# AdaLN attention and mixture of experts: normalisations moved from ScalarE to GpSimd, extras of the steps placed anew, first expert weights copied by VectorE

**Profiler page.** How to read it: one execution, slowest core, us unless ns; L and a number is a source line. 1 busy time by engine, 2 the same in 40 slices (tenths; PEclk the granted TensorE clock), 3 DMA queues, 4 the chain that set the end, 5 groups by cost and what they waited for, 6 DMA issues and landing times.

```text
span 609.3 us, 16330 instructions
## 1 busy us (share of the span) xinstructions
PE 555.7 (91%) x5145; PEld 415.9 (68%) x5146; DVE 469.8 (77%) x1592; ACT 407.6 (67%) x716; POOL 243.1 (40%) x328
## 2 busy tenths in 40 slices
PE   5589999999999999999998997999989999999930
PEld 2244556666567566565665546999989999999930
DVE  5889778889899898998988755687966666666636
ACT  5316778888878878788777676687645565656512
POOL 6301301041642824517435145366654333333326
PEclk9556999999999999999999797999989999999975
DMA  4441567732242333323332011112422111111148
GB/s 124 137 134 53 153 194 185 210 95 89 77 120 74 99 106 90 108 81 108 103 93 65 2 40 30 42 41 64 121 78 61 45 51 45 44 52 47 38 145 285
DMA packets 61510, 56.80 MB, mean 93 GB/s; under 512 B 11156, under 2 KB 55572, under 8 KB 61444
## 3 DMA queue, kind: packets, MB, share of 16 engines
q1 hardware_dynamic: 56548, 44.88, 26.2%
q0 software_dynamic: 4320, 8.99, 4.6%
q10 hardware_dynamic: 576, 2.10, 0.9%
HBM read 36.92 MB, written 18.45 MB: 91 GB/s over the span
## 4 chain that ended last, share of the span: by engine, by line
PE 76%; DVE 9%; DMA 4%; issue 4%; POOL 3%; ACT 2%; SPq 1%; POOLq 0%; ACTq 0%; DVEq 0%
PE psN L955 20%; PE psO L564 11%; PE psO L966 10%; PE psN L530 7%; PE psT L545 6%; PE psN L532 4%; PE psT L547 4%; DVE negm L1401 2%; PE psM L572 2%; DVE st L1338 1%; PE psM L590 1%; PE psT L945 1%; PE psM L638 1%; PE psM L595 1%; PE psM L600 1%
## 5 line engine op out<-in xcount | busy, mean ns | idle before, releaser
L1401 DVE TENSOR_REDUCE negm<-psN 128x1 f32<-128x512 f32 (+3 forms) x352 | 209.7, 632 | 32.0 <-PE psN L532 31.3
L1083 ACT ACTIVATE probs<-psT 128x512 f32<-128x512 f32 x320 | 180.2, 595 | 43.8 <-PE psT L547 40.3
L955 PE MATMUL psN<-probs 128*128 128x128 f32 x1136 | 141.8, 279 | 3.0 <-ACT probs L1276 2.9
L955 PEld LDWEIGHTS psN<-probs 128*128 128x128 f32 x1136 | 135.7, 196 | 3.4 <-issue 3.4
L2141 POOL DMA_INDIRECT expert_out<-kst_all,dest x71 | 69.1, 974 | 104.6 <-DVE kst_all L1909 102.6
L530 PE MATMUL psN<-kst_all,qst_all 74*128 74x256 bf16 (+2 forms) x384 | 103.3, 289 | 2.4 <-DMA kst_all<-k_parts_dram 1.1
L545 PE MATMUL psT<-qst_all,kst_all 74*128 74x256 bf16 (+2 forms) x384 | 100.7, 280 | 3.0 <-DMA qst_all<-mrow 2.3
L564 PE MATMUL psO<-probs,vaug 128*32 128x512 f32 (+3 forms) x1024 | 94.5, 447 | 0.1
L532 PE MATMUL psN<-kst_all,qst_all 117*128 117x128 bf16 x512 | 93.7, 228 | 0.3
L1276 ACT ACTIVATE probs<-gu_w 128x1024 f32 x71 | 74.9, 1056 | 25.1 <-PE psN L955 23.9
L547 PE MATMUL psT<-qst_all,kst_all 117*128 117x128 bf16 x512 | 86.1, 222 | 0.0
(11 more groups left out here) (239 smaller groups left out, 723.5 us busy)
## 6 DMA issues: line engine op xcount, KB each, us to landing
qst_all<-q_parts_dram SPq DMA_DIRECT2D x96, 96.0 KB
kst_all<-k_parts_dram SPq DMA_DIRECT2D x96, 96.0 KB
kst_all<-dispatched SPq DMA_DIRECT2D x71, 66.0 KB
q_parts_dram<-qparts SPq DMA_DIRECT2D x24, 128.0 KB, 2.4
k_parts_dram<-kparts SPq DMA_DIRECT2D x24, 128.0 KB, 1.8
xall<-in_x SPq DMA_DIRECT2D x8, 256.0 KB, 3.5
gu_w<-in_gateT SPq DMA_DIRECT2D x4, 512.0 KB, 5.1
gu_w<-in_upT SPq DMA_DIRECT2D x4, 512.0 KB, 4.9
```

The source lines that it names most:

```text
L955: mm = pe.matmul(bank[par][:, c * P:(c + 1) * P], ew[par][:, half, c * P:(c + 1) * P], xgT[par], start=True, stop=True)
L1083: nc.scalar.activation(probs[:, g % 2, 512 * u:512 * (u + 1)], psT[:, u % TBANKS, :], ACT.Exp, scale=SOFTMAX_SCALE).then_inc(exp_done, 1)
L1401: nc.vector.tensor_reduce(dst, src, axis=AX.X, op=ALU.max, negate=True).then_inc(nat_done, 1)
```

**Timings so far.**

| what | before |
|---|---|
| time, median of 3 runs | 606.82 us |
| profiled execution: its time, its span | 611.05 us, 609.3 us |
| PE, PEld busy over the span | 555.7 us (91%), 415.9 us (68%) |
| DVE, ACT, POOL busy over the span | 469.8 us (77%), 407.6 us (67%), 243.1 us (40%) |
| 180 to 220 us (attention), busy | PE 39.94, DVE 36.02, ACT 33.49, POOL 18.41 us of 40 |
| 340 to 380 us (change of stage), busy | PE 34.51, DVE 23.89, ACT 28.30, POOL 16.90 us of 40 |
| 460 to 580 us (experts), busy | PE 120.00, DVE 81.79, ACT 70.70, POOL 42.12 us of 120 |
| granted TensorE clock, share of full | 1.00 at 60 to 300 us, 0.94 at 300 to 340, 0.89 at 340 to 380 |

**Computes.**

```python
h = _layernorm(x) * (1 + ca) + sa                    # x: 8 batches x 512 tokens x 128
q, k, v = h @ Wq.T, h @ Wk.T * scale, h @ Wv.T       # 16 heads of 8, causal softmax
ln = _layernorm(attention(q, k, v)) * gamma + beta
x = x + ga * (ln @ Wo.T)
h = _layernorm(x) * (1 + cb) + sb
bids = sigmoid(h @ conf_w.T + conf_b) * wealth       # 8 experts, the 2 highest bids win
y_e = (silu(h @ gate_w[e].T) * (h @ up_w[e].T)) @ down_w[e].T      # 512 hidden
x = x + gb * sum over the 2 experts of softmax(top bids)[e] * y_e
```

**Modification.** The twelve tile normalisations of each batch from the third on (four tiles of x, of the attention output and of the sum) leave ScalarE's program, where they were `activation` with scale and bias, and become `tensor_scalar` (multiply, add) on GpSimd; for the first two batches x is normalised by VectorE as before. GpSimd's step is written anew. On TensorE, VectorE and ScalarE the extras of the steps (parts of `values`, turns, `keep_...`, `route` pieces, `gate_out`, `max_high` and `max_low`) get other places between the same units. After the last step VectorE copies the weights of the first expert tile, and ScalarE loads the SiLU table before its last `keep_values`. The core of the diff:

```diff
             def gate_up(i, u):
                 j, par = U * i + u, u % 2
                 pe.wait_ge(xgT_ready, j + 1)
-                pe.wait_ge(ew_ready, j + 1)
+                if isinstance(i, int) and j == 0:
+                    pe.wait_ge(ew_first, 1)
+                else:
+                    pe.wait_ge(ew_ready, j)
                 if not (isinstance(i, int) and j < 2):
...
-            def h_norm(b, tiles=range(TB)):
-
-                if 0 in tiles:
-                    act.wait_ge(rsr_ready, b + 1)
-                    if has_earlier(b):
-                        act.wait_ge(h2_ready, b)
-                for n in tiles:
-                    last = nc.scalar.activation(xn2[:, n, :], xall[:, b, n, :], ACT.Identity, scale=rstd2[:, n:n + 1],
-                                                bias=shift2[:, n:n + 1])
-                if TB - 1 in tiles:
-                    last.then_inc(xr_ready, 1)
-
-            def x_norm(b, tiles):
-
-                if 0 in tiles:
-                    if isinstance(b, int) and b == 2:
-                        act.wait_ge(sx_ready, 1)
-                    act.wait_ge(xT_full, b)
-                for n in tiles:
-                    last = nc.scalar.activation(xn[:, n, :], xall[:, b, n, :], ACT.Identity,
-                                                scale=rstd[:, bass.ds(b, 1), n], bias=shiftX[:, bass.ds(b, 1), n])
-                if TB - 1 in tiles:
-                    last.then_inc(xn_ready, 1)
-
-            def o_norm(b, tiles=range(TB)):
-
-                if 0 in tiles:
-                    act.wait_ge(rso_ready, b + 1)
-                    if has_earlier(b):
-                        act.wait_ge(lnT_full, b)
-                for n in tiles:
-                    last = nc.scalar.activation(onn[:, n, :], on[:, n, :], ACT.Identity, scale=rstdO[:, n:n + 1],
-                                                bias=shiftO[:, n:n + 1])
-                if TB - 1 in tiles:
-                    last.then_inc(onn_ready, 1)
-
...
             all_steps(step)
-            h_norm(B - 2, (2, 3))
+            nc.scalar.preload_act_table(ACT.Silu)
             keep_values(B - 1, 3)
             L = B - 1
 
             def between(j):
 
-                if j == 2:
-                    o_norm(L)
                 if j == 3:
                     keep_attn(L)
                     keep_h(L - 1)
                 if j == 6:
                     keep_z(L - 1)
-                if j == 7:
-                    h_norm(L)
                 if j == 9:
                     keep_h(L)
                 if j == 10:
                         keep_weights(*at(i, u + 1))
                     silu(i, u)
 
-            nc.scalar.preload_act_table(ACT.Silu)
             act.wait_ge(ew_in, 16 * 12)
             act.wait_ge(tiles_ready, 1)
             act.wait_ge(pv_done, TB * (STEPS - 1))
-            keep_weights(0, 0)
             for j in range(N1):
...
+                    if b == B - 1:
+                        first_weights()
+
+            def first_weights():
+
+                dve.wait_ge(ew_in, 16 * 12)
+                dve.wait_ge(pv_done, TB * (STEPS - 1))
+                e = dve.value_load(tile_w_i[0:1, 0:1], min_val=0, max_val=NX - 1)
+                V.tensor_copy(ew[0].rearrange("p k f -> p (k f)"),
+                              gu_w[:, bass.ds(e, 1)].rearrange("p o k f -> p (o k f)")).then_inc(ew_first, 1)
 
...
+            def norm(src, rs, sh, dst, done):
+
+                for n in range(TB):
+                    last = gp.tensor_scalar(dst[:, n, :], src[:, n, :], rs(n), sh(n), ALU.mult, ALU.add)
+                last.then_inc(done, 1)
+
+            def x_norm(b):
+                if b == 2:
+                    pool.wait_ge(sx_ready, 1)
+                pool.wait_ge(xT_full, b)
+                norm(xall[:, b], lambda n: rstd[:, b, n:n + 1], lambda n: shiftX[:, b, n:n + 1], xn, xn_ready)
+
+            def o_norm(b):
+                pool.wait_ge(rso_ready, b + 1)
+                if has_earlier(b):
+                    pool.wait_ge(lnT_full, b)
+                norm(on, lambda n: rstdO[:, n:n + 1], lambda n: shiftO[:, n:n + 1], onn, onn_ready)
+
+            def h_norm(b):
+                pool.wait_ge(rsr_ready, b + 1)
+                if has_earlier(b):
+                    pool.wait_ge(h2_ready, b)
+                norm(xall[:, b], lambda n: rstd2[:, n:n + 1], lambda n: shift2[:, n:n + 1], xn2, xr_ready)
+
...
             def step(b, g):
-                if g == 0 and has_batch(b - 2):
-                    h_scale(b - 2)
-                if g == 0 and has_batch(b + 1) and has_earlier(b):
-                    low(b + 1, qres, qparts, q_mid, q_parts)
-                if g == 0 and has_batch(b - 2):
-                    h_shift(b - 2)
-                if g == 1 and has_batch(b - 1):
-                    o_inv(b - 1)
-                scatter_step(b, g, 0)
-                if g == 3 and has_batch(b - 1):
-                    h_inv(b - 1)
-                if g == 1 and has_batch(b - 2):
-                    count(b - 2)
-                scatter_step(b, g, 1)
-                scatter_step(b, g, 2)
-                if g == 0 and has_batch(b + 1):
-                    low(b + 1, kres, kparts, k_mid, k_parts)
-                scatter_step(b, g, 3)
-                if isinstance(b, int) and (b, g) == (0, 1):
-                    x_inv(slice(2, B), 3)
-                    x_shift(slice(2, B))
-                if g == 2 and has_batch(b - 1):
-                    add_attn(b - 1)
+                if g == 0:
+                    if has_batch(b - 2):
+                        h_scale(b - 2)
+                        h_shift(b - 2)
+                    if has_batch(b + 1) and has_earlier(b):
+                        low(b + 1, qres, qparts, q_mid, q_parts)
+                    if has_batch(b + 1):
+                        low(b + 1, kres, kparts, k_mid, k_parts)
+                elif g == 1:
+                    if has_batch(b - 1):
+                        o_inv(b - 1)
+                    if has_batch(b - 2):
+                        count(b - 2)
+                    if has_batch(b - 1):
+                        o_norm(b - 1)
+                    if b == 0:
+                        x_inv(slice(2, B), 3)
+                        x_shift(slice(2, B))
+                elif g == 2:
+                    scatter_step(b, g, 0)
+                    scatter_step(b, g, 1)
+                    scatter_step(b, g, 2)
+                    scatter_step(b, g, 3)
+                    if has_batch(b - 1):
+                        add_attn(b - 1)
+                elif g == 3:
+                    if has_batch(b + 2):
+                        x_norm(b + 2)
+                    scatter_step(b, g, 0)
+                    if has_batch(b - 1):
+                        h_inv(b - 1)
+                    scatter_step(b, g, 1)
+                    scatter_step(b, g, 2)
+                    if has_batch(b - 1):
+                        h_norm(b - 1)
+                    scatter_step(b, g, 3)
 
             x_inv(slice(0, 1), 1)
             pool.wait_ge(rs_ready, 1)
             h_scale(L - 1)
             o_inv(L)
             h_shift(L - 1)
+            o_norm(L)
 
             def ahead(j):
 
                 if j == 5:
                     h_inv(L)
                 if j == 6:
+                    h_norm(L)
                     h_scale(L)
                     h_shift(L)
```

One of the placements on TensorE (step g = 0; those of the other steps and engines are of the same kind):

```diff
                 if g == 0:
                     if there(b, g, 2):
                         nat(*step_at(b, g, 2), 0)
+                    if there(b, g, -1):
+                        values(*step_at(b, g, -1), 1)
                     scores(b, g, 0)
                     if there(b, g, 2):
                         nat(*step_at(b, g, 2), 1)
                     scores(b, g, 1)
-                    if there(b, g, -1):
-                        values(*step_at(b, g, -1), 1)
                     if there(b, g, 2):
                         nat(*step_at(b, g, 2), 2)
-                    scores(b, g, 2)
                     if there(b, g, -2):
                         turn_values(*step_at(b, g, -2))
+                    scores(b, g, 2)
                     if there(b, g, 2):
                         nat(*step_at(b, g, 2), 3)
                     scores(b, g, 3)
-                    if there(b, g, 2):
-                        nat(*step_at(b, g, 2), 4)
                     if there(b, g, -1):
                         values(*step_at(b, g, -1), 2)
+                    if there(b, g, 2):
+                        nat(*step_at(b, g, 2), 4)
                     if there(b, g, 1):
                         turn_max(*step_at(b, g, 1))
                     scores(b, g, 4)
...
```

More of the change, by code:

```diff
@@ L682, in step @@
                     scores(b, g, 3)
+                    if there(b, g, -1):
+                        values(*step_at(b, g, -1), 2)
                     if there(b, g, 2):
                         nat(*step_at(b, g, 2), 4)
-                    if there(b, g, -1):
```

(93 more changed lines are left out.)

77 lines of the change are left out of this document (16 added, 61 removed).

**Predicted.** The prediction took all three large engines as nearly full in attention and TensorE as full in the expert stage. It summed 4 us for attention and 4 for the change of stage, 8 off 606.8: 599.0 us, range 592.5 to 606.0.

**After the run.** Run time went up by 3.3%.

The changed kernel takes 628.96 us (median of 10 runs, 627.62 to 630.91) against 607.87 us for the kernel before beside it: 1.033 times as long, 95% interval 1.0297 to 1.0364. The profiled execution took 629.37 us with a span of 627.4 us.

What follows compares the result with a forecast made beforehand.

Steps and rivals of the forecast that it cites:

- ScalarE's relief gives back 4 us: Attention stage: taking twelve normalised tiles per batch off ScalarE returns part of TensorE's 17.8 us of waits, 4 us in all.
- GpSimd stays below full, and o, h and x reach their transposes in time: Attention stage: the tiles add 4 to 6 us per batch on GpSimd, busy 18.4 of 40 us, without late deliveries.
- The change of stage gives 4 us: Between attention and experts: VectorE's weight copy and the earlier table load start expert matmuls near 366.5 instead of 371.09; 4 us counted.
- The expert stage shifts unchanged: Expert stage, TensorE busy 120 of 120 us: it starts earlier and keeps its length.
- The strongest way to the other side: Attention: GpSimd tiles of about 1 us delay scatters and k's low part, eight batches stall 1.5 us each, 611 us; slower 0.13.

**Why the prediction was wrong.**

The forecast was 599.0 us, 8 us faster; the kernel became 21 us slower.

**Main cause.** Attention became 24 us longer, by two things that were each shown by itself. First, GpSimd's queue: with the normalisations alone moved to GpSimd the kernel took 627.93 us (before beside it 609.0), as the shifted rows came late and TensorE waited 8.5 us for them and 2.9 us for x; with the same normalisations on GpSimd but its queue mended (x normalised in step 2, two buffers for the rows, the last scatter behind them) it took 606.28 us (before beside it 609.84). Second, the new places of the extras on TensorE, VectorE and ScalarE, which alone gave 619.34 us (before beside it 609.0). The two do not add up: 18.9 and 10.3 us alone, less 3.5 us for the change of stage, are 25.7 for 21.1 measured. One reason is seen in batch 4: with the normalisations alone TensorE waited there for rows, and step 0 took 11.44 us; with the new places too it did not wait for them, and the step took 9.90 us.

**"ScalarE's relief gives back 4 us": wrong, no batch at full clock gained more than 0.04 us by it.** The reason given was the 17.8 us that TensorE's weight loads waited for exponentials. With the queue mended, ScalarE was busy 28.80 us in a batch for 33.13, yet the batch took 39.60 us for 39.64, and the same row of waits even read larger:

```profile
PEld psT L544 <- ACT probs L1046: 21.3, 49, 0.8
```

These are waits of 0.8 us at most at a ring of two banks. The likely reading, which no run separates, is that TensorE is ahead, meets a full bank, and loses nothing unless its following work is late as well. ScalarE had 6.5 us of idle time in the batch already.

That kernel was 3.6 us faster than the kernel before beside it (606.28 for 609.84 us), but not by shorter batches. In the profiles 1.1 us lie at the change of stage (5.9 for 7.0 us, as ScalarE has nothing to normalise there), and the rest goes along with the clock: from 100 to 580 us the execution of before had three stretches of half clock and this one had none. Runs with a like clock take like times: where the mean granted clock was 0.946 or more, before took 605.1 to 608.9 us and this kernel 605.0 to 607.9 us. Whether the relief makes such stretches rarer is not shown.

**"GpSimd stays below full, and o, h and x reach their transposes in time": the first half held, the second was wrong, and this step cost most.** The size was right: 449 ns a tile, 1.8 us for four, 5.3 us more in a batch. Fullness was the wrong measure for an engine that works in order with dated deliveries. The trace of the changed kernel shows the queue in step 0 of batch 3, which starts at 171.45:

```profile
172.77 1.74 POOL L1962 TENSOR_SCALAR xn<-xall,rstd,shift 128x128 f32<-128x128 f32 x4
174.67 1.02 POOL L2020 DMA_INDIRECT dispatched<-rows,slots  x1 [0.16 <-issue]
175.72 1.28 POOL L1995 TENSOR_TENSOR xn<-xn,modbc 128x512 f32<-128x512 f32 x1
178.54 1.26 POOL L2001 TENSOR_TENSOR rows<-xn,modbc 128x512 f32<-128x512 f32 x1 [1.55 <-DMA dispatched<-rows,slots]
```

```profile
179.95 0.63 PE L626 MATMUL psM<-identf,rows 128*128 128x128 f32 x4 [2.40 <-POOL rows L2001]
```

The normalisation of h stands ahead of the last scatter of the batch before. That scatter is issued at 174.67, and the shift must not overwrite the rows until it has landed, so the shift starts at 178.54 and the transpose waits 2.40 us. In the kernel before, ScalarE normalised h while GpSimd issued its scatters; the same two operations in the same step, which starts there at 167.22:

```profile
172.29 1.27 POOL L2027 TENSOR_TENSOR rows<-xn,modbc 128x512 f32<-128x512 f32 x1
```

```profile
173.76 0.61 PE L626 MATMUL psM<-identf,rows 128*128 128x128 f32 x4
```

The rows were done at 6.3 us of the step for a transpose at 6.5: 0.2 us of slack, against an added 1.8 us. The Trainium skill, page "PSUM — Partial Sum Buffer", section "Engine vs sequencer instructions", says that the queues of ScalarE, VectorE and GpSimd are strict FIFO. The trace agrees: the four operations of GpSimd start in the order of its program, and the shift sits behind the scatter though its input is ready.

**The clock on top.** TensorE's clock has two levels here, 2.4 and 1.2 GHz. In attention the changed kernel runs at the lower one from 181.5 to 188.3, from 270.2 to 277.0 and from 355.5 to 365.8 us:

```profile
181.50:188.30 6.80, 6.80 (x32) 3.94 (x31) 4.36 (x18) 3.09 (x7) 0.53 (x1) 0.50 0.40 119
270.20:277.00 6.80, 6.80 (x32) 3.25 (x31) 5.05 (x20) 2.94 (x6) 0.00 (x0) 0.50 0.44 130
355.50:365.80 10.30, 10.30 (x54) 6.35 (x51) 6.73 (x22) 4.65 (x10) 0.00 (x0) 0.50 0.01 2
```

Each stretch begins 0.4 to 2.3 us after the end of a wait for rows (of 2.40, 1.08 and 1.93 us); a fourth such wait, of 1.49 us, was followed by none. The kernel before had one such stretch in attention, 2.1 us after its one wait for rows, of 1.5 us; with the queue mended, where the one wait for rows is of 0.6 us, there is none from 100 to 580 us. So the waits are the likely cause of the falls, but no run changed the clock by itself. The batches tell the price: batches 3 and 5, which hold the first two stretches, are 8.0 and 5.7 us longer than before, and batches 0, 1, 2, 4 and 6 are 1.1 to 2.0 us longer each. Batch 7 is 2.2 us longer, against one that held a stretch before too.

**The new places were not priced at all.** The sum had no term for them, as no engine got more work by them. With all three engines' new places alone they cost 1.65 us in each full batch at full clock. The length of a step depends on the parts of `values` in it, which last 1.00 us with 512 columns and 0.79 with 384. Counted from exponential to exponential, step 2 has one part of 512 more and is 1.07 us longer, as it should be. Step 0 has one part of 384 less and is only 0.23 us shorter. Step 3 has 384 in place of 512 columns in one part, and yet is 0.34 us longer, and step 1 has the same parts in other places and is 0.47 us longer. With TensorE's new order alone a batch is 2.7 us longer, 1.0 of it by waiting for a bank that ScalarE empties later; the rest is the same loss, so it comes with that order. TensorE hardly stands still for it (busy 40.96 us of the 41.30 of a batch). Which single place does it (a `values` part ahead of the first scores, `turn_max` away from `values`, two parts that stood side by side and no longer do) was not tried and stays open.

**"The change of stage gives 4 us": right in mechanism and nearly in size.** It was 7.0 us from the last exponential to the first expert matmul and became 3.7. The copy on VectorE and the sooner table load alone made it 5.7 us, the normalisations on GpSimd alone 5.9. The kernel with the copy and the table load alone took 605.47 us for 609.0, but only 1.3 us of that are seen in this gap; the rest goes with stretches of half clock that its profile lacks.

**"The expert stage shifts unchanged": nearly.** It reads 2.7 us shorter (238.2 to 235.5), but ahead of the last 23 us, which run at half clock in every profile, the one before has 8 us more at half clock in it (371.1 to 376.0 and 444.3 to 447.7) and the one after none. With the copy and the table load alone there is none either, and it took 234.3 us.

**The strongest way to the other side named the right place with the wrong price.** It had the scatters and the parts behind the tiles coming late, by tiles of 1 us, and 611 us. Tiles of 0.45 us were enough, because the slack was 0.2 us and a DMA landing stood behind the late scatter. In the chances it got 0.13.

**What to carry to other kernels.**

Before work is moved to an idle engine, list what that engine delivers and by when: the slack of each delivery at its consumer (here 0.2 us), not the engine's busy share (46%), says what may stand ahead of it, and a delivery that waits for a DMA of an earlier entry of the same queue is late by the landing too. Short waits at a small ring of buffers are no gain in store by themselves (here 17.8 us of them, and a batch that stayed as long): count a gain from relieving an engine only where a long wait of its consumer names it. New places for work of the same amount need a price of their own, and producer and consumer programs must be moved together: TensorE's new order alone cost 16 us here, 8.1 of them in waits for a bank that ScalarE emptied in its old order. Look at the clock of each stretch before a difference of a few us between two profiles is put down to an edit.

**What else the runs showed of the hardware.**

A VectorE cast and GpSimd's operations can hold each other up. With the queue mended, the cast of k's middle part takes 1155 ns in the median, before 468 ns. In batch 4 it starts 0.2 us after a GpSimd operation and ends 0.3 us after that one's end:

```profile
215.55 1.15 POOL L1977 TENSOR_TENSOR qparts<-qres,qparts 128x512 bf16<-128x512 f32 x1
215.77 1.22 DVE L1320 CAST kparts<-kres 128x512 bf16<-128x512 f32 x1
217.07 1.16 POOL L1977 TENSOR_TENSOR kparts<-kres,kparts 128x512 bf16<-128x512 f32 x1 [0.36 <-DVE kparts L1320]
```

By the Trainium skill, page "SBUF — State Buffer", section "SBUF: two separate sides", VectorE and GpSimd share a pair of ports as an exclusive lock: a VectorE operation that uses both of its port pairs, or reads two inputs from SBUF, and a GpSimd operation exclude each other, and the one that comes second blocks until the other's instruction is done. These records agree in the main: the cast ends only after the GpSimd operation, though 0.3 us after it, where casts that no GpSimd operation overlaps take 0.43 us. In batch 4 it cost no time: VectorE is busy 36.48 us for 35.65, and the batch is as long. Batches 3 and 5 have the same slow cast and are 0.4 and 0.6 us longer; whether it has a part in that is not shown.
